# Two local-attention stacks: another order of the calls on GpSimd, VectorE, ScalarE and TensorE

### What does this kernel compute?

```python
h = shift_token(x)                       # the last 64 channels come from the token before
q, k, v = split(h @ wqkv)                # heads of 64 channels
q, k = l2norm(q) * qs, l2norm(k) * ksc
q, k = rotary_xpos(q, k)
sim = einsum('bhwid,bhwjd->bhwij', window(q) * 8, window_and_one_before(k))
o = softmax(masked(sim)) @ window_and_one_before(v)
x = x + o @ wo
h = layer_norm(shift_token(x)) * lg + lb
a, g = split(h @ w1 + b1)
x = x + (a * gelu(g)) @ w2 + b2
```

### Which lines change?

In all four engine programs of `local_stack` the list of calls of a turn is put into another order, and the point at which the list begins is moved. On VectorE `divide` is replaced by its four calls, two `reciprocals` and two `divided`, so that others can stand between them. The operations, their number, the buffers, the banks and the semaphores that each call waits for are the same. The diff, cut to its core, with the indentation shortened:

```diff
@@ -478,27 +478,27 @@
...
 for i in range(-1, N + 1):
-    turn_half(i, 1, "q")
-    norms(i, 0, "k")
-    turn_half(i, 1, "k")
...
-    norms(i, 2, "k")
-    norms(i, 3, "q")
     turn_half(i, 3, "k")
-    norms(i, 3, "k")
     summed_k(i, 3)
     turn_half(i + 1, 0, "q")
     turn_half(i + 1, 0, "k")
     norms(i + 1, 0, "q")
     summed_k(i + 1, 0)
+    norms(i + 1, 0, "k")
+    norms(i + 1, 1, "q")
+    turn_half(i + 1, 1, "q")
+    norms(i + 1, 1, "k")
+    turn_half(i + 1, 1, "k")
+    turn_half(i + 1, 2, "q")
...
@@ -672,62 +672,74 @@
...
 for i in range(-1, N + 1):
...
-    floor(i, 1, "q")
-    straight(i, 1, "q")
-    scaled(i, 0, "k")
-    add_attention(i - 1, 0)
-    squares(i, 1, "k")
-    straight(i, 1, "k")
+    squares(i, 2, "q")
     summed_q(i, 1)
-    floor(i, 1, "k")
     add_attention(i - 1, 1)
-    squares(i, 2, "q")
+    floor(i, 2, "q")
+    feed_norm(i - 1)
     squares(i, 2, "k")
-    feed_norm(i - 1)
-    floor(i, 2, "q")
     scaled(i, 1, "q")
+    scaled(i, 1, "k")
     feed_scale(i - 1)
-    scaled(i, 1, "k")
     straight(i, 2, "q")
+    floor(i, 2, "k")
     summed_q(i, 2)
+    squares(i, 3, "q")
+    scaled(i, 2, "q")
+    straight(i, 2, "k")
+    squares(i, 3, "k")
     row_max(i, 0)
+    floor(i, 3, "q")
     subtract(i, 0)
-    squares(i, 3, "q")
-    straight(i, 2, "k")
-    floor(i, 2, "k")
-    scaled(i, 2, "q")
-    squares(i, 3, "k")
-    floor(i, 3, "q")
+    feed_hidden(i - 1)
     row_max(i, 1)
+    subtract(i, 1)
+    scaled(i, 2, "k")
+    floor(i, 3, "k")
     straight(i, 3, "q")
-    subtract(i, 1)
-    feed_hidden(i - 1)
-    floor(i, 3, "k")
     summed_q(i, 3)
-    scaled(i, 2, "k")
+    scaled(i, 3, "q")
+    reciprocals(i, 0, 0)
+    reciprocals(i, 0, 1)
     straight(i, 3, "k")
-    scaled(i, 3, "q")
-    divide(i, 0)
     add_feed(i - 1)
+    divided(i, 0, 0)
+    divided(i, 0, 1)
+    scaled(i, 3, "k")
+    if (i + 1) % SEQ == 0 and i + 1 >= SEQ and has(i + 1):
+        tables((i + 1) // SEQ)
+    row_max(i, 2)
+    reciprocals(i, 1, 0)
+    reciprocals(i, 1, 1)
+    subtract(i, 2)
+    divided(i, 1, 0)
+    divided(i, 1, 1)
+    straight(i + 1, 0, "q")
+    squares(i + 1, 0, "q")
+    row_max(i, 3)
+    floor(i + 1, 0, "q")
+    subtract(i, 3)
+    squares(i + 1, 0, "k")
+    floor(i + 1, 0, "k")
+    summed_q(i + 1, 0)
+    straight(i + 1, 0, "k")
+    reciprocals(i, 2, 0)
+    reciprocals(i, 2, 1)
+    divided(i, 2, 0)
+    divided(i, 2, 1)
+    squares(i + 1, 1, "q")
+    squares(i + 1, 1, "k")
+    scaled(i + 1, 0, "q")
+    reciprocals(i, 3, 0)
+    floor(i + 1, 1, "q")
+    reciprocals(i, 3, 1)
+    divided(i, 3, 0)
+    straight(i + 1, 1, "q")
+    divided(i, 3, 1)
+    floor(i + 1, 1, "k")
+    add_attention(i, 0)
+    scaled(i + 1, 0, "k")
+    straight(i + 1, 1, "k")
@@ -852,50 +864,50 @@
...
 for i in range(-1, N + 1):
-    exponentials(i - 1, 1)
-    copy_qk(i - 1, 2, "q")
-    copy_qk(i - 1, 2, "k")
...
-    copy_qk(i, 0, "k")
-    copy_chunk(i, 3, "q")
-    copy_chunk(i, 3, "k")
-    copy_qk(i, 1, "q")
-    square(i, 3, "q")
-    square(i, 3, "k")
-    copy_fhT(i - 1)
     copy_chunk(i, 3, "v")
     copy_qk(i, 1, "k")
+    gates(i - 1)
     exponentials(i, 0)
-    gates(i - 1)
+    copy_qk(i, 2, "q")
+    exponentials(i, 1)
     copy_pT(i, 0)
+    copy_qk(i, 2, "k")
+    copy_qk(i, 3, "q")
+    copy_pT(i, 1)
+    copy_hT(i + 1)
+    copy_oT(i, 0)
+    copy_qk(i, 3, "k")
+    copy_chunk(i + 1, 0, "q")
+    copy_chunk(i + 1, 0, "k")
+    square(i + 1, 0, "q")
+    exponentials(i, 2)
+    square(i + 1, 0, "k")
+    copy_chunk(i + 1, 0, "v")
+    copy_pT(i, 2)
+    exponentials(i, 3)
+    copy_chunk(i + 1, 1, "q")
+    copy_chunk(i + 1, 1, "k")
+    square(i + 1, 1, "q")
+    square(i + 1, 1, "k")
+    copy_pT(i, 3)
+    copy_oT(i, 1)
+    copy_chunk(i + 1, 1, "v")
+    copy_oT(i, 2)
+    copy_chunk(i + 1, 2, "q")
+    square(i + 1, 2, "q")
+    copy_oT(i, 3)
+    copy_qk(i + 1, 0, "q")
+    copy_chunk(i + 1, 2, "k")
+    square(i + 1, 2, "k")
+    copy_shifted(i)
+    copy_chunk(i + 1, 2, "v")
+    copy_qk(i + 1, 0, "k")
+    copy_chunk(i + 1, 3, "q")
+    copy_chunk(i + 1, 3, "k")
+    copy_qk(i + 1, 1, "q")
+    square(i + 1, 3, "q")
+    square(i + 1, 3, "k")
+    copy_fhT(i)
@@ -1086,6 +1098,27 @@
     free[B_DOWN] = zf_done.sem, zf_done.done(f)
 for i in range(-1, N + 1):
+    scores(i - 1, 3)
+    chunk(i, 0, "v")
+    turn_p(i - 1, 2)
+    chunk(i, 1, "q")
+    chunk(i, 1, "k")
+    values(i - 1, 2)
+    turn_p(i - 1, 3)
+    chunk(i, 1, "v")
+    turn_o(i - 1, 1)
+    values(i - 1, 3)
+    turn_o(i - 1, 2)
+    chunk(i, 2, "q")
+    out_project(i - 1, 0)
+    turn_qk(i, 0, "q")
+    turn_o(i - 1, 3)
+    chunk(i, 2, "k")
+    out_project(i - 1, 1)
+    shift_tokens(i - 1)
+    chunk(i, 2, "v")
+    turn_qk(i, 0, "k")
+    chunk(i, 3, "q")
     chunk(i, 3, "k")
     turn_qk(i, 1, "q")
     scores(i, 0)
@@ -1096,41 +1129,20 @@
     hidden(i - 1, 1)
     hidden(i - 1, 2)
     scores(i, 1)
+    turn_qk(i, 2, "q")
+    down(i - 1)
     turn_p(i, 0)
+    turn_qk(i, 2, "k")
     values(i, 0)
-    turn_qk(i, 2, "q")
+    turn_qk(i, 3, "q")
     turn_p(i, 1)
-    turn_qk(i, 2, "k")
-    down(i - 1)
-    turn_qk(i, 3, "q")
     scores(i, 2)
+    turn_h(i + 1)
+    turn_o(i, 0)
+    values(i, 1)
     turn_qk(i, 3, "k")
-    values(i, 1)
-    turn_o(i, 0)
-    turn_h(i + 1)
-    scores(i, 3)
     chunk(i + 1, 0, "q")
-    turn_p(i, 2)
     chunk(i + 1, 0, "k")
-    values(i, 2)
-    turn_p(i, 3)
-    chunk(i + 1, 0, "v")
-    chunk(i + 1, 1, "q")
-    turn_o(i, 1)
-    values(i, 3)
-    turn_o(i, 2)
-    chunk(i + 1, 1, "k")
-    chunk(i + 1, 1, "v")
-    turn_o(i, 3)
-    turn_qk(i + 1, 0, "q")
-    chunk(i + 1, 2, "q")
-    out_project(i, 0)
-    chunk(i + 1, 2, "k")
-    out_project(i, 1)
-    shift_tokens(i)
-    chunk(i + 1, 2, "v")
-    turn_qk(i + 1, 0, "k")
-    chunk(i + 1, 3, "q")
```

More of the change, by code:

```diff
@@ L501, in _ @@
                     summed_k(i + 1, 0)
+                    norms(i + 1, 0, "k")
[4 more added lines that the diff above has]
+                    turn_half(i + 1, 2, "q")
+                    summed_k(i + 1, 1)
+                    deviation(i)
+                    norms(i + 1, 2, "q")
+                    norms(i + 1, 2, "k")
+                    turn_half(i + 1, 2, "k")
+                    turn_half(i + 1, 3, "q")
+                    summed_k(i + 1, 2)
+                    norms(i + 1, 3, "q")
+                    norms(i + 1, 3, "k")
             @block.vector
```

### What did one profiled run look like?

The page is one execution under the profiler, slowest core; times in us unless marked ns, Lnnn a source line. Parts: engine busy times, 40 slices in busy tenths (PEclk is TensorE's granted clock), DMA queues, the critical chain, the costliest instruction groups (busy, mean ns, idle before and its releaser), DMA issues. The chain is left out here.

```text
span 1111.7 us, 25015 instructions; the slowest of 8 cores (1099.6 to 1111.7 us)
## 1 busy us (share of the span) xinstructions
PE 926.8 (83%) x7471; PEld 641.4 (58%) x7471; DVE 695.2 (63%) x1606; ACT 539.4 (49%) x1039; POOL 545.2 (49%) x499
## 2 busy tenths in 40 slices
PE   4999668898898988989889897687777788777898
PEld 3666435665565665655656555545664555556576
DVE  4755367878888788778887775283445555542333
ACT  0333155566666766667666673332214554542311
POOL 5000097976978779778797693113115435511000
PEclk9999787899999989999899998888667778988799
DMA  6300030325315214412431130160411102100000
GB/s 182 101 6 9 6 61 15 70 40 133 73 25 147 41 35 104 104 36 47 125 72 40 35 66 9 48 183 1 118 52 31 23 15 35 20 16 1 1 1 10
DMA packets 139205, 59.31 MB, mean 53 GB/s; under 512 B 122913, under 2 KB 135714, under 8 KB 137922
## 3 DMA queue, kind: packets, MB, share of 16 engines
q1 hardware_dynamic: 139074, 57.71, 22.6%
HBM read 29.90 MB, written 0.52 MB: 27 GB/s over the span
## 5 line engine op out<-in xcount | busy, mean ns | idle before, releaser
L455 POOL TENSOR_TENSOR lo_t<-lo_qc,lo_table 128x256 f32<-128x256 f32 x192 | 176.1, 938 | 113.3 <-ACT lo_qc L763 48.0
L438 POOL TENSOR_TENSOR lo_rn<-lo_ssq,lo_power 128x8 f32<-128x8 f32 x96 | 183.8, 1918 | 0.0
L926 PE MATMUL bank<-lo_wqkv,lo_hT 128*128 128x512 f32 x288 | 145.9, 611 | 5.4 <-ACT lo_hT L741 2.5
L572 DVE TENSOR_TENSOR lo_qr<-lo_t,lo_rn 128x512 f32<-128x512 f32 x96 | 96.2, 1002 | 42.7 <-POOL lo_rn L438 34.3
L943 PE MATMUL bank<-ident_sb,lo_qr 128*128 128x128 f32 x384 | 70.2, 313 | 35.0 <-DVE lo_hu L656 24.3
L943 PEld LDWEIGHTS bank<-ident_sb,lo_qr 128*128 128x128 f32 x384 | 48.3, 159 | 74.0 <-issue 73.6
L119 POOL MEMSET n_power<- 128x2 f32 x8 | 0.8, 101 | 181.0 <-POOLq L1226 101.2
L763 ACT ACTIVATE lo_qc<-bank 128x512 f32<-128x512 f32 x96 | 56.1, 598 | 42.1 <-PE bank L926 41.6
L551 DVE TENSOR_TENSOR lo_t<-lo_qc,lo_table 128x512 f32<-128x512 f32 x96 | 69.3, 722 | 8.9 <-ACT lo_qc L763 5.6
L790 ACT ACTIVATE lo_kbd<-bank 64x512 f32<-64x512 f32 x96 | 56.7, 591 | 31.9 <-PE bank L943 30.6
L65 PE MATMUL bank<-ident_sb 128*128 128x128 f32 x334 | 53.3, 328 | 15.7 <-PEq L2707 9.0
(11 more groups left out here) (344 smaller groups left out, 2044.4 us busy)
## 6 DMA issues: line engine op xcount, KB each, us to landing
lo_vw<-lo_vtok SPq DMA_DIRECT2D x180, 128.0 KB, 3.4
lo_wqkv<-in_lo_Wqkv_dram SPq DMA_DIRECT2D x6, 1536.0 KB, 8.0
rf_W<-in_rf_W_dram SPq DMA_DIRECT2D x2, 2048.0 KB, 13.3
lt_vw<-lt_vtok SPq DMA_DIRECT2D x28, 128.0 KB, 3.0
lo_wo<-in_lo_Wo_dram SPq DMA_DIRECT2D x6, 512.0 KB, 8.6
lo_w<-in_lo_W_dram SPq DMA_DIRECT2D x6, 341.0 KB, 4.1
lt_wqkv<-in_lt_Wqkv_dram SPq DMA_DIRECT2D x2, 768.0 KB, 7.6
lo_w<-in_lo_W_dram SPq DMA_DIRECT2D x6, 192.0 KB, 4.2
```

Of the source, the lines that this page charges most:

```text
L438: pool.tensor_tensor(out=rn[:, n % 4, :], in0=ssq[:, n % 4, :], in1=power[:], op=ALU.pow)\
L455: last = pool.tensor_tensor(out=dst[:, :, o:o + 32], in0=src[:, :, s:s + 32], in1=table[:, i // SEQ % 2, u // 2, row, o:o + 32].unsqueeze( ...
L572: dve.tensor_tensor(out=fresh(qr[:, n % 4, :], HD), in0=fresh(t1[:, n % TB, :], HD), in1=rn[:, n % 4, :].unsqueeze(2).to_broadcast([P, 8, ...
L926: pe.matmul(psum[bank][:], hT[:, i % 2, t * P:(t + 1) * P], wqkv[:, i // SEQ % 2, col:col + CW], start=True, stop=True).then_inc(qkv_ready ...
```

### How fast was the old version?

| | |
|---|---|
| time, median of three runs | 1113.94 us (1107.63 to 1122.69) |
| profiled execution: its time is its span, slowest core (core 4) | 1111.7 us |
| spans of the eight cores | 1099.6 to 1111.7 us |
| TensorE (PE) busy | 926.8 us (83%) |
| VectorE (DVE) busy | 695.2 us (63%) |
| GpSimd (POOL) busy | 545.2 us (49%) |
| ScalarE (ACT) busy | 539.4 us (49%) |
| lo_hT written (start of a turn of lo), first and last of 12 | 136.8 and 634.9 us |

### What was expected?

TensorE, busy 88.84 of 100 us in the first stack, was taken as nearest to a bound. Gains of 8 + 3 - 3 + 3, about 11 us, and a little more from unpriced shuffles gave 1101 us, range 1065 to 1128.

### Faster or slower?

New time over old: 0.936, so faster.

The changed kernel takes 1046.06 us (median of four runs, 1042.11 to 1046.11) beside 1115.57 us for the kernel before. The ratio is 0.936, with a 95% interval of 0.9309 to 0.941: about 70 us less, where the prediction had 1101 us and a range of 1065 to 1128.

The account below looks back on a forecast made before the run.

Parts of the forecast that it names:

- the first: First stack: TensorE, busy 88.84 of 100 us, is nearest to a bound; a new order touches only its waits, some 60 us.
- A new order removes no work: Both stacks: reordering leaves the work as it is, so it can only touch the time in which TensorE waits.
- the wait for the transposed probabilities: First stack, ahead of the values: four transposes now stand between, so some 8 of 12.4 us should go.
- the wait for the gated tile: First stack, ahead of q's transposes for unit 2: less cover but earlier gates, 0 to 6 of 24.3 us gained.
- The 3 us feared at the shift of the tokens: First stack, wait for z ahead of the token shift: 6.0 us may grow, 3 us given back.
- The way to a slower end: Softmax of units 0 and 1 waits behind table load and gates: 2 us in each of 16 turns, about 1146 us.
- The second stack: The stack lt, with a third as many turns as the first stack, adds some 3 us of gain.

### Why was the prediction wrong?

The prediction had the direction and missed the size: 1.2% forecast, 6.4% measured.

**The step that failed is the first: that TensorE is the nearest thing to a bound, and that a new order can touch only TensorE's waits.** In the first stack (12 turns, 47.6 of the 68 us on the core that was read) the turn is set by a loop through GpSimd. A turn of it is GpSimd's work, 35.7 us in the kernel before, then 7.2 us in which its last sum goes over VectorE, TensorE and ScalarE to the next turn's first projection, for which GpSimd waits (the hand-over), and 2.4 us of other waits. TensorE, busy for 86% of that time, follows outside the hand-over. Four runs bear this out. Seven matmuls put into TensorE's largest wait, the one for the gated hidden tile of the feed-forward part, took up that wait from 22.2 to 4.5 us and kept TensorE's granted clock up (0.98 instead of 0.95), and the time stayed (ratio 1.0005). A shorter instruction for the norms, GpSimd's costliest group, took 4.1% off the kernel before with every list as it was. GpSimd's old list put back into the changed kernel took the first stack's turn from 40.9 to 45.1 us, nearly its whole gain. And one call, the scores of the last unit put back ahead of the next turn's projections in the changed kernel, made GpSimd wait 3.1 us longer at the hand-over and the turn 3.2 us longer.

Busy shares did not show this. The 100 us that the prediction read set TensorE and GpSimd further apart (89 and 75%) than the whole stack does on the same core (87 and 79%). A sum that comes out does not show it either: counted on TensorE, the same 48 us are 29.5 us less idle time and 18.5 us less busy time. The run with the filled wait tells the two accounts apart, as TensorE's higher clock gave nothing by itself.

**The main cause of the gain** is therefore that the four new lists together shorten this loop from 45.3 to 40.9 us: 3.2 us from the hand-over (7.2 to 4.0), 3.4 from GpSimd's busy time (35.7 to 32.3), less 2.2 of other waits that grew. That the hand-over stands on the loop is shown by the run with the scores put back. VectorE waits for the same projections (38.4 us in the stack instead of 8.3), so this run doesn't tell whether GpSimd's wait or VectorE's is the one that counts. That the norms stand on the loop is shown by the run that shortened them, but it took 12.2 us a turn off GpSimd's busy time and only 3.5 off the turn, and it freed VectorE of its wait for the norms too (31.8 to 3.3 us in the stack). What GpSimd's busy time alone is worth is therefore not shown. VectorE's order belongs to the loop as well: with GpSimd's old list put back, 2.7 of the 4.2 us that the turn lost are GpSimd's other waits, mostly for VectorE's products (69.4 us in the stack instead of 22.0).

What makes the busy time shorter is read from the traces and was not tried by itself: GpSimd's and VectorE's instructions lengthen each other less. A norm takes 1784 instead of 1920 ns on average, a half turn's product 806 instead of 944, VectorE's scaling of q and k 689 instead of 992, while VectorE's first product went the other way, from 722 to 778. One such meeting in the kernel before:

```profile
437.53 1.28 POOL L467 TENSOR_TENSOR lo_t<-lo_t 128x512 f32<-128x512 f32 x1
...
437.81 1.55 DVE L572 TENSOR_TENSOR lo_qr<-lo_t,lo_rn 128x512 f32<-128x512 f32 x1 [0.78 <-POOL lo_rn L438]
```

The scaling starts inside GpSimd's sum and ends 0.55 us after it, for 1.55 us instead of 0.69. The Trainium skill's page "SBUF — State Buffer" (section "SBUF: two separate sides") says that VectorE, in an instruction with two SBUF inputs, and GpSimd, in one that reads SBUF, take a shared pair of ports in turn, whole instructions at a time, so that the later one waits. The trace agrees in this meeting to within 0.14 us: a scaling that waited out the whole sum would end 0.69 us after it.

**"A new order removes no work"** was true of the instructions and not of their time: in the first stack VectorE was busy 39 us less, GpSimd 38, TensorE 18.5, TensorE's at a granted clock of 0.99 instead of 0.95.

**The two waits of TensorE that were priced** moved the way that was forecast: the wait for the transposed probabilities gave some 6 us of the 8 forecast, the wait for the gated tile 13 instead of 0 to 6. The second is a follower: in the run with that wait filled the time came back as a wait for VectorE's scaled q and k (6.7 to 15.8 us). The first was not tried by itself. The 3 us feared at the shift of the tokens did not come (6.0 us in both kernels).

**The way to a slower end**, the softmax held up behind the feed-forward gates, shows as a wait of VectorE of 14.6 us for the gates in the first stack, where it had none. The kernel is faster all the same; what this wait costs was not tried.

**The second stack** was put at 3 us and gave 14.8 between its first and last turn, 36.1 to 31.2 us a turn. It kept 31.5 with GpSimd's old list in the changed kernel, so that list isn't the reason there. With the new lists on TensorE and ScalarE alone it took 38.5 us a turn, with those on GpSimd and VectorE alone 41.2; with the new hand-over alone in the old lists it took 34.8. Which part of the other three lists gives the gain was not isolated and stays open.

**The gain belongs to the lists as a set.** The new lists on TensorE and ScalarE alone made the kernel 7.3% slower, those on GpSimd and VectorE alone 9.5%. The new hand-over alone in the old lists cut GpSimd's wait there by 1.8 us a turn and gave it back as 2.8 us of waits inside its turn (ratio 1.011). Two norms moved one place forward in GpSimd's old list gave 0.8%.

### What carries over to other kernels?

Where programs run in order on several engines, look for the loop that closes from one turn to the next before pricing waits: take an engine's wait at the seam between two turns (here GpSimd's 7.2 us of 45.3) and follow it back over the other engines until it comes to that engine's own last instruction. The engine with the highest busy share can be a follower: if idle work in its wait raises its granted clock and the time stays, its speed behind that wait isn't what the turn waits for. A list that is good among its partners can be bad among others, so judge a new order as a set, and find its cause by undoing one call in the new set.

### What did the runs show of the hardware?

On TensorE (core 4 of the kernel before) an idle stretch of 2.17 us was followed by some 3.4 us at a granted clock of 0.50. In four other turns looked at, the idle stretch was 2.13 to 2.19 us, and the time at 0.50 was 3.4 us in three of them and 6.8 in one. Keeping TensorE at work through that stretch raised the stack's mean from 0.95 to 0.98 (core 1), and the kernel's time did not move. The power of a 128x8 tile on GpSimd took between 1.63 and 2.18 us on the core that was read; an addition of the same tile took 0.43 us on average.
